# A state-space kernel with attention and routed experts: the last chunk of the state-space stage in two halves, and the expert loop's ScalarE and VectorE bodies in another order

## The chip, the cores and the metric

The kernel runs on one core of a Trainium2 chip. The metric is the device time of one execution in microseconds, the median of repeated runs.

## The reference

Three parts, in float32. `NCH` is 8 sequences, a row is 512 wide.

```python
dA = (1.0 + dtA / 2) / (1.0 - dtA / 2)
V = jnp.exp(jnp.log(dA)[:, :, None] * l)             # 256 channels, 64 states, 512 steps
K = 2.0 * jnp.einsum('chn,hnl->chl', Ct, V).real     # state-space part: h = K, (8, 256, 512)
h = jnp.concatenate([cls, h], axis=1)                # 8 x 257 tokens
h = h + attention(layernorm(h))                      # 16 heads, one key/value head, causal
x = layernorm(h)
scores = jnp.sqrt(jax.nn.softplus(x @ router_w.T))   # top 4 of 32 experts, normalised: probs
for e in range(32):                                  # inner width 256
    g, u = jnp.clip(x @ wg[e].T, -7, 7), jnp.clip(x @ wu[e].T, -7, 7)
    out += probs[:, e, None] * ((silu(g) * u) @ wd[e].T)
h = h + out + shared_expert(x)
```

## The kernel before

Four stages follow one another: `ssm_stage`, `attention_stage`, `route_stage`, `expert_stage`. A stage begins when all engines have reached the end of the one before. Every engine's program is written out by hand, with semaphores between them; nothing reorders it.

**State-space stage.** The 256 channels are two halves `p` of 128 index positions `i`, which lie with their 64 states on the 128 partitions. The positions are worked in `CHUNKS` = 8 chunks of `IC` = 16, in two sets of buffers by turns. For each chunk ScalarE copies the low powers into `ssm_v` and `ssm_q` (`copy_low`, L150 and L151); VectorE doubles them three times, eight instructions each time (L272 to L282), a `done` behind every group, which waits for its last instruction; TensorE multiplies (L320), which the trace shows as 128 matmuls a chunk; ScalarE copies PSUM into `ssm_c` (L177); SyncE stores it to DRAM (`ssm_rows`, L138, 128 partitions, runs of 256 bytes) and, when that has landed, loads it back into the token layout `H` in two transfers (L134, 16 partitions each). Behind the last chunk VectorE also computes `at_wl`, `at_ol` (L286, L287) and two additions on the cls row. SyncE waits for all loads before it leaves the stage.

**Expert stage.** The routed tokens lie sorted by expert in slots of 128 rows; 84 slots are used here. A step s works on one slot. The loop `Fori` runs over blocks of `UN` = 4 steps, n = 0 to 3, with a test at its head (`used`, L1599) that every engine reads from `slot_info`: branch, load and test are called the turn below. In step s, in program order:

- TensorE: first half of gate/up of slot s+1 into `ex_gu` (L1662, 4 matmul instructions in the trace), transposes of slot s's activations `ex_act` into `ex_ta` (L1691, 2), second half of gate/up s+1 (4), transposes of the gathered rows of slot s+2 into `ex_tx` (L1653, 4), down projection of slot s into `ex_y` (L1699, 4).
- ScalarE: silu of the clipped gate `ex_gc` into `ex_sil` (L1715), copy of `ex_ta` into `ex_actT` (L1717), scaling of `ex_y` by the rows' shares into `ex_ys` (L1721), which waits for `y_full`, `sent` and `share_ready`.
- VectorE: clips gate and up into `ex_gc` and `ex_uc` (L1740, L1741), multiplies `ex_sil` and `ex_uc` into `ex_act` (L1744), copies `ex_tx` into `ex_xT` for slot s+2 (`take_rows`, L1729). Two such copies stand ahead of the loop.
- GpSimd: the scatter of `ex_ys`, which adds to the output in DRAM (L1789); copies `ex_share` and `ex_sidx` (L1761, L1764) for later slots; then waits for `tx_taken` and `share_ready` and gathers the rows of slot s+6 (L1753, L1756).
- SyncE: loads the weights of slot s+5, 1.5 MB, where that slot is an expert's first (L1616); waits for the scatter of slot s and tells GpSimd and ScalarE (`landed`, `sent`).

`tx_full` counts what TensorE has transposed, `tx_taken` what VectorE has copied away.

## Time and profile before

| | us |
|---|---|
| median of 3 runs | 1200.99 (1200.95 to 1202.49) |
| the profiled execution | 1207.62 |
| its span | 1205.80 |
| TensorE matmul busy | 992.2 (82%) |
| TensorE weight load busy | 556.2 (46%) |
| VectorE busy | 594.5 (49%) |
| GpSimd busy | 385.3 (32%) |
| ScalarE busy | 306.7 (25%) |
| state-space stage, from the start to attention's first work | 172.1 |
| expert stage, from its first matmuls on | 662.8 to 1205.8 |

The span runs from the first to the last instruction of the core. Matmuls are pipelined and their ends are modelled, so TensorE's rows are best read start to start. In the timeline a row is start, duration, engine, line, operation, written tile <- read tiles, and in brackets the idle time ahead of it and what ended it. PE is TensorE, DVE VectorE, ACT ScalarE, POOL GpSimd, SPq the transfers that SyncE issues.

### The profile page before, as it was taken

What the parts mean: (1) busy time and instruction counts of PE and PEld (TensorE: products, weight loads), DVE (VectorE), ACT (ScalarE), POOL (GpSimd) and SP (SyncE); (2) the same over time, 40 slices, a digit from 0 to 9 for tenths busy, and PEclk for the clock granted to TensorE, in tenths of its full rate; (3) what the DMA queues carried; (4) which work ended last, traced back from release to release, by engine and by line L of the source; (5) the groups of instructions that cost most, each with busy time, mean ns of one, the idle gap of its engine ahead of it and who ended that gap; (6) DMA issues with size and microseconds to landing.
All of it is one profiled execution on the core that took longest, in us unless ns stands there. A gap on an engine that the chain in (4) does not pass through costs nothing. (4 is left out here: it accounts for less than half of the span.)

```text
span 1205.8 us, 19591 instructions
## 1 busy us (share of the span) xinstructions
PE 992.2 (82%) x4768; PEld 556.2 (46%) x4786; DVE 594.5 (49%) x1601; ACT 306.7 (25%) x595; POOL 385.3 (32%) x550
## 2 busy tenths in 40 slices
PE   0544337899999997488986899999999999999994
PEld 0334327676676653333434344444444444444442
DVE  7999952666666553619893222222322222222321
ACT  2011012444444332241031122222222222222221
POOL 0000012233332110200065355555545555455543
PEclk9876758899999988698998899999999999999998
DMA  4033322222222110100232567776786887765694
GB/s 159 1 71 72 86 53 53 55 56 56 54 56 55 35 24 2 62 19 1 95 142 75 164 141 193 192 175 161 194 240 139 248 244 183 201 140 141 141 278 92
DMA packets 59393, 137.07 MB, mean 114 GB/s; under 512 B 23328, under 2 KB 24992, under 8 KB 54576
## 3 DMA queue, kind: packets, MB, share of 16 engines
q1 hardware_dynamic: 40048, 89.35, 22.7%
q0 software_dynamic: 19296, 47.10, 20.3%
q8 instruction: 27, 0.44, 0.2%
q14 instruction: 22, 0.18, 0.1%
HBM read 176.21 MB, written 35.70 MB: 176 GB/s over the span
## 5 line engine op out<-in xcount | busy, mean ns | idle before, releaser
L1662 PE MATMUL ex_gu<-ex_wt,ex_xT 128*128 x680 | 324.0, 599 | 15.9 <-DVE ex_uc L1741 8.5
L1789 POOL DMA_INDIRECT out_dram<-ex_ys,ex_sidx x84 | 133.9, 1595 | 180.9 <-ACT ex_ys L1721 125.4
L1662 PEld LDWEIGHTS ex_gu<-ex_wt,ex_xT 128*128 128x128 f32 x680 | 121.5, 191 | 146.7 <-issue 146.7
L1729 DVE COPY ex_xT<-ex_tx 128x512 f32<-128x512 f32 x86 | 59.5, 692 | 250.9 <-PE ex_tx L1653 250.9
L1699 PE MATMUL ex_y<-ex_wt,ex_actT 128*128 x336 | 158.1, 593 | 0.0
L1721 ACT ACTIVATE ex_ys<-ex_y,ex_share 128x512 f32<-128x512 f32 x84 | 57.7, 687 | 294.3 <-PE ex_y L1699 287.3
L844 DVE CUSTOM_DVE_ANT_0 at_masked<-at_S,at_mask 128x129 f32<-128x129 f32 (+1 forms) x256 | 80.6, 352 | 68.6 <-PE at_S L530 68.2
L1756 POOL DMA_INDIRECT ex_xg<-x_rows,ex_gidx x90 | 90.6, 1007 | 73.5 <-POOL ex_gidx L1753 71.4
L320 PE MATMUL ssm_ps<-ssm_v,ssm_q 64*64 64x64 f32 x1024 | 47.9, 278 | 66.6 <-DVEq L283 66.6
L1744 DVE TENSOR_TENSOR ex_act<-ex_sil,ex_uc 128x256 f32<-128x256 f32 x84 | 36.2, 430 | 118.5 <-ACT ex_sil L1715 118.5
L320 PEld LDWEIGHTS ssm_ps<-ssm_v,ssm_q 64*64 64x64 f32 x1024 | 46.8, 187 | 68.4 <-DVEq L283 68.4
L1699 PEld LDWEIGHTS ex_y<-ex_wt,ex_actT 128*128 128x128 f32 x336 | 57.3, 190 | 40.2 <-issue 40.2
L972 POOL TENSOR_TENSOR at_cl<-at_watt,at_ch 128x512 fp32r<-128x512 f32 x16 | 20.5, 1279 | 171.6 <-ACT at_ch L688 171.6
L530 PE MATMUL at_S<-at_KS,at_QS 96*128 96x258 f32 x256 | 65.4, 336 | 9.8 <-DVE at_nmax L844 6.7
L1653 PEld LDWEIGHTS ex_tx<-ex_ident,ex_xg 128*128 128x128 f32 x344 | 43.2, 142 | 53.8 <-issue 53.8
L1182 PE MATMUL rt_p<-rt_xT,rt_sgu 128*128 128x512 f32 (+1 forms) x160 | 62.2, 548 | 5.3 <-DVE rt_uc L1357 4.6
L1761 POOL COPY ex_share<-ex_xg 128x1 f32 x86 | 65.8, 765 | 0.4 <-issue 0.4
L742 ACT ACTIVATE at_pt<-at_X 128x512 f32<-128x512 f32 x96 | 52.4, 595 | 50.6 <-PE at_X L554 34.0
L1764 POOL COPY ex_sidx<-slot_rows 128x1 uint32 (+1 forms) x85 | 64.7, 761 | 0.0
L1542 POOL TENSOR_SCALAR rt_rowsel<-rt_iota,rt_posf 128x128 bf16<-128x128 f32 x36 | 30.7, 876 | 102.4 <-DVE rt_posf L1477 102.4
L530 PEld LDWEIGHTS at_S<-at_KS,at_QS 96*128 96x128 f32 x256 | 46.0, 199 | 30.8 <-DVE at_nmax L844 17.3
L509 PE MATMUL at_G<-at_xh,at_wh 128*128 128x256 f32 x192 | 57.4, 299 | 3.0 <-DVE at_xl L834 3.0
(293 smaller groups left out, 1594.7 us busy)
## 6 DMA issues: line engine op xcount, KB each, us to landing
ex_wt<-in_wexp_dram SPq DMA_DIRECT2D x89, 1536.0 KB
at_QS<-at_qh SPq DMA_DIRECT2D x64, 128.0 KB, 2.3
x_rows<-rt_xa SPq DMA_DIRECT2D x16, 272.0 KB
ssm_rows<-ssm_c SPq DMA_DIRECT2D x8, 512.0 KB, 3.8
H<-ssm_rows SPq DMA_DIRECT2D x16, 256.0 KB, 3.9
at_QS<-at_ql SPq DMA_DIRECT2D x32, 128.0 KB, 2.3
out_dram<-H SPq DMA_DIRECT2D x16, 256.0 KB
at_watt<-in_watt_dram SPq DMA_DIRECT2D x1, 1536.0 KB, 8.5
```

What stands on the lines that cost most here:

```text
L320: last = nc.tensor.matmul(ps[n][h, i, :], qb[n][h, r, i].rearrange("q c a -> q (c a)"), vb[n][h, r, i, :], start=(r == 0), stop=(r == 1))
L530: M(S[k % 2][:, 0:NK], QS[0:STACK, b % 2, p, h // 4, h % 4, :], KS[0:STACK, b % 2, :], start=True, stop=True).then_inc(s_full, 1)
L844: V.tensor_tensor_reduce(masked[:, k % 2, 0:keys], S[k % 2][:, 0:keys], mask[:, 257 - keys:257], -1.0, 3.0e38, ALU.add, ALU.min, nmax[:, p ...
L1182: last = M(gu[m][:, 0:n], sgu[:, kc, 128 * m:128 * m + 128], xT[:, kc, 128 * tiles[0]:128 * tiles[0] + n], start=(kc == 0), stop=(kc == KC ...
L1662: last = M(gu[n % 2][:], xT[n % 2][:, kc, :], wt[:, bass.ds(base + kc * 2 * FF, 2 * FF)], start=(kc == 0), stop=(kc == KC - 1))
L1699: last = M(yb[n % 2][:], actT[:, c, :], wt[:, bass.ds(base + KC * 2 * FF + c * DM, DM)], start=(c == 0), stop=(c == FC - 1))
L1721: A.activation(ys[n][:], yb[n % 2][:], ACT.Copy, scale=share[:, n:n + 1]).then_inc(y_ready, 1)
L1729: V.tensor_copy(xT[n % 2][:].rearrange("p k t -> p (k t)"), tx[:]).then_inc(tx_taken, 1)
L1756: P.indirect_dma_start(xg[n % 4][:], None, T["x2"], bass.IndirectOffsetOnAxis(ap=gidx[n % 4][:], axis=0)).then_inc(gathered[n % 4], 16)
L1761: P.tensor_copy(share[:, n % 4:n % 4 + 1], xg[n % 4][:, bass.ds(expert + DM, 1)]).then_inc(share_ready, 1)
L1764: P.tensor_copy(sidx[n % UN][:], slot_rows[:, bass.ds(slot, 1)]).then_inc(sidx_ready, 1)
L1789: P.indirect_dma_start(T["acc"], bass.IndirectOffsetOnAxis(ap=sidx[n][:], axis=0), ys[n][:], None, compute_op=ALU.add).then_inc(scattered[ ...
```

## The change

In the state-space stage chunks become units: seven of 16 positions and two of 8. All engines loop over the nine units; a half unit uses the front of its buffers, packed. The `ssm_zq` factors are laid out so that each half finds its own in one piece, which makes four copies of two.

In the expert stage ScalarE runs silu of step n ahead of the scaling of step n-1, within a block of four; the block's last scaling stands at its end. VectorE copies `ex_tx` at the head of a step and no longer at its end, with one such copy ahead of the loop and not two. GpSimd's gather waits for `tx_full` and no longer for `tx_taken`.

```diff
@@ -62,6 +62,8 @@
     NI = 128
     IC = 16
     CHUNKS = NI // IC
+    HC = IC // 2
+    UNITS = [(ch, ch * IC, IC) for ch in range(CHUNKS - 1)] + [(CHUNKS - 1, NI - IC, HC), (CHUNKS - 1, NI - HC, HC)]
...
+        def factor(pair, u):
+
+            whole, size = pair[u % 2], UNITS[u][2]
+            if size == IC:
+                return whole[:]
+            if len(whole.shape) == 4:
+                return whole[:].rearrange("q r i b -> q (r i b)")[:, 0:2 * size * LB].rearrange("q (r i b) -> q r i b", r=2, b=LB)
+            return whole[:].rearrange("q r i c a -> q (r i c a)")[:, 0:2 * size * AC].rearrange("q (r i c a) -> q r i c a", r=2, c=NCH, a=LA)
...
-            def load_rows(ch):
-
-                sp.wait_ge(k_stored[ch % 2], 16 * (ch // 2 + 1))
-                i0 = ch * IC
+            def load_rows(u):
+
+                ch, i0, size = UNITS[u]
+                sp.wait_ge(k_stored[u % 2], 16 * (u // 2 + 1))
+                row = ch + CHUNKS * (i0 - ch * IC)
                 for p in range(2):
-                    sp.dma_start(tiles[ch:NI:CHUNKS, p], hs[p, i0:i0 + IC]).then_inc(h_loaded, 16)
-
-            for ch in range(CHUNKS):
-                sp.wait_ge(prod_taken, ch + 1)
-                sp.dma_start(rows[:, ch * IC:(ch + 1) * IC, :], kb[ch % 2]).then_inc(k_stored[ch % 2], 16)
-                load_rows(ch)
-            sp.wait_ge(h_loaded, 16 * 2 * CHUNKS)
+                    sp.dma_start(tiles[row:row + CHUNKS * size:CHUNKS, p] if row + CHUNKS * size <= NI else tiles[row:NI:CHUNKS, p],
+                                 hs[p, i0:i0 + size]).then_inc(h_loaded, 16)
+
+            for u, (ch, i0, size) in enumerate(UNITS):
+                sp.wait_ge(prod_taken, u + 1)
+                sp.dma_start(rows[:, i0:i0 + size, :], kb[u % 2][:, 0:size]).then_inc(k_stored[u % 2], 16)
+                load_rows(u)
...
+            def copy_low(u):
+
+                _, i0, size = UNITS[u]
+                if u >= 2:
+                    act.wait_ge(prod_ready, u - 1)
+                nc.scalar.copy(factor(vb, u)[:, :, :, 0:LOW], v0[:, :, i0:i0 + size, :]).then_inc(low_copied, 1)
+                nc.scalar.copy(factor(qb, u)[:, :, :, :, 0:1], q0[:, :, i0:i0 + size, :].unsqueeze(4)).then_inc(low_copied, 1)
...
+                nc.scalar.copy(zq[:].rearrange("q k z h i -> q (k z) h i")[:, :, 0:CHUNKS - 1, IC * r:IC * r + IC],
+                               z[:, 6:9].rearrange("q k z (h i) -> q (k z) h i", i=IC)[:, :, 0:CHUNKS - 1]).then_inc(zq_ready, 1)
+                nc.scalar.copy(zq[:].rearrange("q k z h (s r i) -> q (k z) h s r i", s=2, r=2)[:, :, CHUNKS - 1, :, r],
+                               z[:, 6:9].rearrange("q k z (h s i) -> q (k z) h s i", s=2, i=HC)[:, :, CHUNKS - 1]).then_inc(zq_ready, 1)
...
+            for u, (ch, i0, size) in enumerate(UNITS):
+                n = u % 2
+                act.wait_ge(prod_ready, u + 1)
+                if u >= 2:
+                    act.wait_ge(k_stored[n], 16 * (u // 2))
+                nc.scalar.copy(kb[n][:, 0:size], ps[n][:, 0:size]).then_inc(prod_taken, 1)
+                if u + 2 < len(UNITS):
+                    copy_low(u + 2)
...
+            for u, (ch, i0, size) in enumerate(UNITS):
+                v, q = factor(vb, u), factor(qb, u)
+                first = 2 * (i0 - ch * IC)
+                dve.wait_ge(low_copied, 2 * u + 2)
+                if u == 0:
+                    dve.wait_ge(zq_ready, 4)
...
+            for u, (ch, i0, size) in enumerate(UNITS):
+                n = u % 2
+                v, q = factor(vb, u), factor(qb, u)
+                pe.wait_ge(powers_ready, u + 1)
+                if u >= 2:
+                    pe.wait_ge(prod_taken, u - 1)
+                for i in range(size):
                     for p in range(2):
                         h = slice(64 * p, 64 * p + 64)
                         for r in range(2):
-                            last = nc.tensor.matmul(ps[n][h, i, :], qb[n][h, r, i].rearrange("q c a -> q (c a)"), vb[n][h, r, i, :],
+                            last = nc.tensor.matmul(ps[n][h, i, :], q[h, r, i].rearrange("q c a -> q (c a)"), v[h, r, i, :],
...
@@ -1707,18 +1724,27 @@
                 act.sem_inc(ta_taken, TA_SEED)
                 act.sem_inc(y_ready, Y_SEED)
                 act.sem_inc(sent, SENT_SEED)
+
+                def silu(n, s):
+                    act.wait_ge(gate_ready, s + 1)
+                    A.activation(sil[:], gc[:], ACT.Silu).then_inc(silu_ready, 1)
+
+                def scale_rows(n, s):
+                    act.wait_ge(y_full, s + 1 + W_SEED)
+                    act.wait_ge(sent, s + 1)
+                    act.wait_ge(share_ready, s + 1)
+                    A.activation(ys[n][:], yb[n % 2][:], ACT.Copy, scale=share[:, n:n + 1]).then_inc(y_ready, 1)
+
                 with act.Fori(0, ITERS) as it:
                     with used(act, it):
                         for n in range(UN):
                             s = it * UN + n
-                            act.wait_ge(gate_ready, s + 1)
-                            A.activation(sil[:], gc[:], ACT.Silu).then_inc(silu_ready, 1)
+                            silu(n, s)
+                            if n > 0:
+                                scale_rows(n - 1, s - 1)
                             act.wait_ge(ta_full, s + 1)
                             A.copy(actT[:].rearrange("p c t -> p (c t)"), ta[:, 0:FF]).then_inc(ta_taken, 1)
-                            act.wait_ge(y_full, s + 1 + W_SEED)
-                            act.wait_ge(sent, s + 1)
-                            act.wait_ge(share_ready, s + 1)
-                            A.activation(ys[n][:], yb[n % 2][:], ACT.Copy, scale=share[:, n:n + 1]).then_inc(y_ready, 1)
+                        scale_rows(UN - 1, it * UN + UN - 1)
 
             @block.vector
             def _(dve):
@@ -1731,18 +1757,17 @@
                 dve.sem_inc(tx_taken, TX_SEED)
                 dve.sem_inc(gu_taken, GU_SEED)
                 take_rows(0, 1)
-                take_rows(1, 2)
                 with dve.Fori(0, ITERS) as it:
                     with used(dve, it):
                         for n in range(UN):
                             s = it * UN + n
+                            take_rows(n + 1, s + 2)
                             dve.wait_ge(gu_full, s + 1)
                             V.tensor_scalar(gc[:], gu[n % 2][:, 0:FF], -ALPHA, ALPHA, ALU.max, ALU.min).then_inc(gate_ready, 1)
                             V.tensor_scalar(uc[:], gu[n % 2][:, FF:2 * FF], -ALPHA, ALPHA, ALU.max, ALU.min).then_inc(gu_taken, 1)
                             dve.wait_ge(gu_taken, s + 2)
                             dve.wait_ge(silu_ready, s + 1)
                             V.tensor_tensor(act_[:], sil[:], uc[:], ALU.mult).then_inc(act_ready, 1)
-                            take_rows(n + 2, s + 3)
 
             @block.gpsimd
             def _(pool):
@@ -1767,13 +1792,13 @@
                     gather(n, n, n)
                 pool.wait_ge(gathered[0], 16)
                 take_share(0, 0)
-                pool.wait_ge(tx_taken, 1 + TX_SEED)
+                pool.wait_ge(tx_full, 1)
                 pool.wait_ge(share_ready, 1)
                 gather(4, 0, 4)
                 pool.wait_ge(gathered[1], 16)
                 take_share(1, 1)
                 take_rows_index(0, 0)
-                pool.wait_ge(tx_taken, 2 + TX_SEED)
+                pool.wait_ge(tx_full, 2)
                 pool.wait_ge(share_ready, 2)
                 gather(5, 1, 5)
                 with pool.Fori(0, ITERS) as it:
@@ -1796,7 +1821,7 @@
                             pool.wait_ge(landed, s + 1)
                             pool.sem_inc(pool_turn, 1)
                             take_rows_index(s + 1, n + 1)
-                            pool.wait_ge(tx_taken, s + 3 + TX_SEED)
+                            pool.wait_ge(tx_full, s + 3)
                             pool.wait_ge(share_ready, s + 3)
                             pool.sem_inc(pool_turn, 1)
                             gather(s + 6, n + 2, s + 6)
```

ScalarE, the head of the expert loop before: a block's test, step 0 and the start of step 1. In brackets what an instruction waits for.

```order
L1714 ISA
L1715 ACTIVATE ex_sil<-ex_gc 128x256 [waits ex_gate_ready]
L1717 COPY ex_actT<-ex_ta 128x256 [waits ex_ta_full]
L1718 REGISTER_ALU
L1721 ACTIVATE ex_ys<-ex_y,ex_share 128x512 [waits ex_share_ready,ex_sent,ex_y_full]
L1714 REGISTER_ALU
L1715 ACTIVATE ex_sil<-ex_gc 128x256 [waits ex_gate_ready]
L1717 COPY ex_actT<-ex_ta 128x256 [waits ex_ta_full]
L1718 REGISTER_ALU
```

The same place in the changed kernel, up to step 2:

```order
L1729 ISA
L1730 ACTIVATE ex_sil<-ex_gc 128x256 [waits ex_gate_ready]
L1746 COPY ex_actT<-ex_ta 128x256 [waits ex_ta_full]
L1729 REGISTER_ALU
L1730 ACTIVATE ex_sil<-ex_gc 128x256 [waits ex_gate_ready]
L1733 REGISTER_ALU
L1736 ACTIVATE ex_ys<-ex_y,ex_share 128x512 [waits ex_share_ready,ex_sent,ex_y_full]
L1746 COPY ex_actT<-ex_ta 128x256 [waits ex_ta_full]
L1729 REGISTER_ALU
L1730 ACTIVATE ex_sil<-ex_gc 128x256 [waits ex_gate_ready]
L1733 REGISTER_ALU
L1736 ACTIVATE ex_ys<-ex_y,ex_share 128x512 [waits ex_share_ready,ex_sent,ex_y_full]
```

silu of the next step stands ahead of the scaling `ex_ys`; the copy of `ex_ta` now follows the scaling of the step before.

VectorE, the body of the expert loop before, two steps:

```order
L1740 TENSOR_SCALAR ex_gc<-ex_gu 128x256 [waits ex_gu_full]
L1741 TENSOR_SCALAR ex_uc<-ex_gu 128x256
L1742 REGISTER_ALU
L1744 TENSOR_TENSOR ex_act<-ex_sil,ex_uc 128x256 [waits ex_silu_ready,ex_gu_taken]
L1728 REGISTER_ALU
L1729 COPY ex_xT<-ex_tx 128x512 [waits ex_tx_full]
L1740 TENSOR_SCALAR ex_gc<-ex_gu 128x256 [waits ex_gu_full]
L1741 TENSOR_SCALAR ex_uc<-ex_gu 128x256
L1744 TENSOR_TENSOR ex_act<-ex_sil,ex_uc 128x256 [waits ex_silu_ready,ex_gu_taken]
L1728 REGISTER_ALU
L1729 COPY ex_xT<-ex_tx 128x512 [waits ex_tx_full]
```

In the changed kernel, from the same test on:

```order
L1755 COPY ex_xT<-ex_tx 128x512 [waits ex_tx_full]
L1765 REGISTER_ALU
L1766 TENSOR_SCALAR ex_gc<-ex_gu 128x256 [waits ex_gu_full]
L1767 TENSOR_SCALAR ex_uc<-ex_gu 128x256
L1770 TENSOR_TENSOR ex_act<-ex_sil,ex_uc 128x256 [waits ex_silu_ready,ex_gu_taken]
L1754 REGISTER_ALU
L1755 COPY ex_xT<-ex_tx 128x512 [waits ex_tx_full]
L1766 TENSOR_SCALAR ex_gc<-ex_gu 128x256 [waits ex_gu_full]
L1767 TENSOR_SCALAR ex_uc<-ex_gu 128x256
L1770 TENSOR_TENSOR ex_act<-ex_sil,ex_uc 128x256 [waits ex_silu_ready,ex_gu_taken]
```

The copy into `ex_xT` now leads a step, so that the turn lies ahead of it and not between it and `ex_gc`.

SyncE, the stores and loads of the last two chunks before:

```order
L138 DMA ssm_rows<-ssm_c 128x16x64
L134 DMA H<-ssm_rows 16x8x512 x2
L138 DMA ssm_rows<-ssm_c 128x16x64
L134 DMA H<-ssm_rows 16x8x512 x2
```

In the changed kernel, the last three units:

```order
L152 DMA ssm_rows<-ssm_c 128x16x64
L147 DMA H<-ssm_rows 16x8x512 x2
L152 DMA ssm_rows<-ssm_c 128x8x64
L147 DMA H<-ssm_rows 8x8x512 x2
L152 DMA ssm_rows<-ssm_c 128x8x64
L147 DMA H<-ssm_rows 8x8x512 x2
```

The last chunk's store and pair of loads became two of each, half as large; the loads write 8 partitions each.

## Rows read from the trace of the kernel before

**Rows 1.** The page's 40 slices: the granted TensorE clock in tenths of full speed.

```profile
PEclk9876758899999988698998899999999999999998
```

**Rows 2.** Timeline, one ordinary step of the expert loop (start, us, engine, line, operation, tiles).

```profile
907.75 0.42 DVE L1740 TENSOR_SCALAR ex_gc<-ex_gu 128x256 f32<-128x256 f32 x1
...
908.66 1.88 PE L1662 MATMUL ex_gu<-ex_wt,ex_xT 128*128 x4
...
908.86 0.69 ACT L1721 ACTIVATE ex_ys<-ex_y,ex_share 128x512 f32<-128x512 f32 x1 [3.50 <-PE ex_y L1699]
...
909.45 0.41 ACT L1715 ACTIVATE ex_sil<-ex_gc 128x256 f32<-128x256 f32 x1
...
909.96 0.42 DVE L1744 TENSOR_TENSOR ex_act<-ex_sil,ex_uc 128x256 f32<-128x256 f32 x1 [1.46 <-ACT ex_sil L1715]
...
910.53 0.41 PE L1691 MATMUL ex_ta<-ex_ident,ex_act 128*128 128x128 f32 x2
...
910.78 1.88 PE L1662 MATMUL ex_gu<-ex_wt,ex_xT 128*128 x4
...
912.50 0.60 PE L1653 MATMUL ex_tx<-ex_ident,ex_xg 128*128 128x128 f32 x4
```

**Rows 3.** Timeline, the expert step behind a turn of the loop.

```profile
798.76 1.98 PE L1662 MATMUL ex_gu<-ex_wt,ex_xT 128*128 x4 [0.46 <-DVE ex_uc L1741]
...
799.35 0.42 ACT L1715 ACTIVATE ex_sil<-ex_gc 128x256 f32<-128x256 f32 x1 [0.32 <-issue]
...
800.58 0.38 PE L1691 MATMUL ex_ta<-ex_ident,ex_act 128*128 128x128 f32 x2
...
800.79 1.88 PE L1662 MATMUL ex_gu<-ex_wt,ex_xT 128*128 x4
```

**Rows 4.** Timeline, the expert step in which TensorE waited for weights.

```profile
1180.00 1.98 PE L1662 MATMUL ex_gu<-ex_wt,ex_xT 128*128 x4 [1.34 <-DMA ex_wt<-in_wexp_dram]
...
1181.82 0.38 PE L1691 MATMUL ex_ta<-ex_ident,ex_act 128*128 128x128 f32 x2
```

**Rows 5.** Timeline, the end of the state-space stage.

```profile
140.88 5.46 PE L320 MATMUL ssm_ps<-ssm_v,ssm_q 64*64 64x64 f32 x128 [8.55 <-DVEq L283]
140.91 1.15 DVE L272 TENSOR_TENSOR ssm_products<-ssm_q,ssm_zq 128x256 f32<-128x256 f32 x2
...
154.37 0.68 DVE L282 TENSOR_TENSOR ssm_v<-ssm_products 128x512 f32<-128x512 f32 x1
...
155.16 6.72 PE L320 MATMUL ssm_ps<-ssm_v,ssm_q 64*64 64x64 f32 x128 [8.82 <-DVEq L283]
...
161.91 1.01 ACT L177 COPY ssm_c<-ssm_ps 128x1024 f32<-128x1024 f32 x1 [14.53 <-PE ssm_ps L320]
162.95 0.37 SPq L138 DMA_DIRECT2D ssm_rows<-ssm_c  x1
166.79 1.18 SPq L134 DMA_DIRECT2D H<-ssm_rows  x2
172.10 0.30 ACT L752 CAST at_identb<-at_ident 128x128 bf16<-128x128 f32 x1 [9.17 <-PEq L73]
```

**Rows 6.** Writers of `ex_ys`: count, ns min/median/max, first and last start.

```profile
L1721 ACT ACTIVATE ex_ys<-ex_y,ex_share x84: 687/687/691, 682.3 to 1192.1; 128x512 f32<-128x512 f32 x84
```

**Rows 7.** Groups by line and shape, VectorE, state-space stage (busy us, mean ns).

```profile
L279 DVE TENSOR_TENSOR ssm_q<-ssm_products 128x128 f32<-128x128 f32 x8 | 3.2, 398 | 0.3
...
L281 DVE TENSOR_TENSOR ssm_v<-ssm_products 128x128 f32<-128x128 f32 x8 | 2.3, 282 | 0.0
```

**Rows 8.** DMA issues by tile: count, KB each, median us to landing.

```profile
ssm_rows<-ssm_c SPq DMA_DIRECT2D x8, 512.0 KB, 3.8
H<-ssm_rows SPq DMA_DIRECT2D x16, 256.0 KB, 3.9
...
ssm_par<-in_ssm_par_dram SPq DMA_DIRECT2D x1, 256.0 KB, 2.6
```

**Rows 9.** Timeline, TensorE's first matmuls of the expert stage.

```profile
668.82 5.86 PE L1662 MATMUL ex_gu<-ex_wt,ex_xT 128*128 x8 [4.92 <-issue]
```

45 lines of the change are left out of this document (9 added, 36 removed).

## The prediction

> **What bounds the kernel now.** I read the page's slices first, then the timeline of the state-space tail, then one ordinary step of the expert loop and the two kinds of step that differ from it. All times are of one execution, 1207.62 us with a span of 1205.80; the median of the three timed runs is 1200.99, 6.6 us lower. I work out differences in the profiled execution and take them off the median.
>
> The granted clock stands near the full 2.4 GHz in the last 17 slices, which are the expert stage [rows 1]; this stage is over 40% of the span. In an ordinary expert step [rows 2] TensorE runs four gate/up matmuls from 908.66, two transposes of the activations from 910.53, four gate/up matmuls from 910.78, row transposes from 912.50. The second group needs 1.72 us from its start to the next work (910.78 to 912.50). The first needs 1.87. The missing 0.15 is a wait: ScalarE sits from before 908.86 on the finished `ex_y`, scales the rows, and only then, at 909.45, runs silu, although its input `ex_gc` was ready at 907.75 + 0.42 = 908.17. VectorE's product ends at 909.96 + 0.42 = 910.38, exactly when TensorE wants it (908.66 + 1.72 = 910.38), and the way from VectorE through the semaphore to the weight load is the 0.15. No view puts it down as idle time, because the modelled ends of the matmuls cover it.
>
> Two places show a step without it. At each turn of the loop (one step in four) TensorE starts late from its own turn, and the product is ready in time: 798.76 to 800.58 is 1.82, of which 0.10 is the longer first matmul of that group (1.98 against 1.88), so 1.72; and the transposes to the next group take 0.21, not the 0.25 of the ordinary step [rows 2, 3]. In the one step where TensorE waited 1.34 us for weights, the group again takes 1.82 [rows 4]. So a step with silu in time should be shorter by 0.15 + 0.03 = 0.18 us (I take 0.03 of the 0.04 for rounding).
>
> The state-space stage ends in a chain [rows 5]: VectorE's powers of the last 16 channels (140.91 to 155.05), TensorE's 128 small matmuls (155.16 to 161.88), ScalarE's copy (161.91), the store (162.95), the two loads (166.79), and the attention stage's first work at 172.10. Nothing else runs late there.
>
> **Expert stage, silu ahead of the row scaling.** Added and removed: nothing on TensorE. On ScalarE silu(n) moves ahead of the scaling of n-1. It can start at 908.2 and end at 908.6, before `ex_y` is complete at 908.86, so the scaling is not delayed, and the product is ready 1.2 us before TensorE asks. 84 steps [rows 6] less 21 at a turn less the one that waited for weights are 62 steps: 62 x 0.18 = **-11.2 us**. Ends: 62 x 0.15 = -9.3 if only the bubble goes; 0 if something else is late by the same amount. What is next: `ex_xT` is copied in the shadow of the four `ex_y` matmuls, and its place is tied to TensorE's own order, so a faster step does not press it.
>
> At the turn nothing is gained. ScalarE's scaling of step 3 now stands just ahead of the turn, as it did, and silu(0) behind it: 799.35, with the product in time as before. TensorE's own turn (0.46 idle and 0.10 for the slower first matmul) has the same instructions: 0.
>
> **VectorE's loop body turned by one.** The row copy moves from the end of a step to the head of the next, so VectorE's turn falls into its wait for `ex_tx` and no longer between the copy and `ex_gc`. At a turn `ex_gc` came 0.5 us late, but silu there waits for ScalarE's own turn, so this hides: 0. In the very first step it does not: silu there follows `ex_gc`. I take -0.2 for it. One row copy less at the end costs and gives nothing.
>
> **GpSimd waits for `tx_full` in place of `tx_taken`.** Its gather may go 0.7 us earlier, the length of a row copy, but the same instruction also waits for the `ex_share` copy, which GpSimd itself has just begun. Cover gone, the gather still has some four steps before TensorE needs it: 0.
>
> **What the faster steps press on.** The one weight load that came late [rows 4] hangs on scatters landing and on the loads ahead of it, not on TensorE. The five ordinary steps before it would put TensorE there 5 x 0.18 = 0.9 us sooner. Ends 0 and +0.9, and I take **+0.8**, since the chain ahead of that load is mostly transfers.
>
> **State-space stage, last chunk in two.** VectorE issues 24 more instructions of half the size. The 24 of the last chunk took 14.14 us for 10,752 columns; a column costs (684 - 282)/384 = 1.05 ns by L281's two sizes [rows 5, 7] (0.68 us is the 512 column one), so 11.3 us, leaving 2.9, or 0.12 each. Part of that is not fixed: the strided forms are dearer by the column (398 ns against 282 for 128 columns [rows 7]), which halves with them, about 0.6 us. So between +2.2 and +2.9, taken **+2.3**: the last powers at 157.35, the first half's at about 149.1. ScalarE must have refilled the buffer for the second half by 149.1; it is free from the previous chunk's copy at about 147.4 and needs under 1 us: no wait.
> TensorE then has 64 matmuls where 128 took 6.72 us in this place and 5.46 one chunk earlier, at a higher granted clock: 3.4 or 2.7 [rows 5]. I take 3.4, the same place: **-3.4**.
> ScalarE's copy halves from 1.01: **-0.4**. The store halves to 256 KB. Its 512 KB take 3.8 us; 256 KB over 128 partitions took 2.6 for `ssm_par` [rows 8]. Ends -1.2 and 0; I take **-0.9**, since runs of 256 bytes stay.
> The two loads halve too. By bytes alone, between the same rows, they could save 1.2. But 256 KB into 16 partitions take 3.9 us where 256 KB into 128 take 2.6 [rows 8], so what counts is bytes per partition, and those stay: each load fills 8 partitions where it filled 16. I take **0**. The Trainium skill, DMA: Bandwidth & Descriptors, section "Why a DMA increments its semaphore by 16 and not by 1", says that a transfer is spread over the largest number of engines, up to 16, that divides the outermost dimension; by it 8 rows use 8 engines and the sum is the one above, where a pure count of bytes would make it 1.2 us lower; the 3.9 us into 16 partitions agree with it as far as one size can.
> Extra work hidden: four `ssm_zq` copies for two, while VectorE builds low powers; the first half's store and loads, done under the second half's powers; `at_wl`, `at_ol` and the cls additions, which move 2.3 us later and still end by about 164.5, ahead of the loads.
> Sum of the stage: 2.3 - 3.4 - 0.4 - 0.9 = **-2.4**. Ends: +2.9 - 2.7 - 0.4 = -0.2, and 2.2 - 3.4 - 0.4 - 1.2 - 1.2 = -4.0. Attention starts behind a barrier, so it moves whole; its ramp from the low clock may fall by up to 1 us either way.
>
> **Sum.** -11.2 - 0.2 + 0.8 - 2.4 = -13.0. Against 1207.62 that is 1194.6; against the median, **1188.0 us**.
>
> **The rivals.**
> A. The bubble has another owner (a fixed cost of switching to the transposes), and the expert stage keeps its pace. Then only the tail gains: 1201.0 - 2.6 = 1198.4. For it: no view shows the wait as one. Against it: the 1.82 groups, where the same switch costs nothing.
> B. The tail gains nothing, because the second half's matmuls, store and loads behave as their dear ends: 1201 - 10.6 = 1190.4. For it: the fixed costs are seen only from afar.
> C. Slower. The step is already near what weight loads and scatters allow. They then hold the old pace, and TensorE waits for weights at expert switches with idle time long enough that its clock falls. At the stage's start, after 4.92 us of idle, eight matmuls took 5.86 us, where at 0.43 each they need 3.6 [rows 9]: 2.3 us a time. With the 1.34 of the late load that is 3.6 a switch. It decides from four such switches on (4 x 3.6 = 14.4 against 13.0 gained); five of the 32 experts give 1201 - 13 + 18 = 1206. Against it: only one step waits for weights at all now, and 1.34 us did not cost the clock there.
> D. The change does not do what it says: no reordering by a scheduler stands between this code and the engines, so silu is ahead. The tail's halves could still be serial, if ScalarE's refill is late; that is within B.
>
> **How the numbers follow.** The forecast case 0.78, B 0.08, A 0.09, C 0.03, and 0.02 for no change at all. About 0.2% (2.4 us) is what a measurement of this kernel can tell from none; A is just beyond that bound and half of it would read as the same. Faster 0.91, same 0.06, slower 0.03. The expert term alone may be 9.3 and the tail 0.2 to 4.0: 1184.5 to about 1192. The range that holds 8 in 10 is 1184.5 to 1192.0; A and C are left out.
>
> **What would show it.** In ordinary steps the first gate/up group takes 1.72 us to the transposes and silu stands ahead of the scaling; scalings are 5.81 us apart where they were 5.99, and about 6.55 at turns as before. The last scaling comes 10 to 11 us closer to the first. The late weight load stalls about 2 us. In the tail the last matmuls start near 157.3, the last store at 160.7 to 161.4, attention's first work near 169.7. I am wrong if the first group still takes 1.87, if the `ex_ys` wait moves into TensorE, or if several steps wait for weights.

## The result and the profile after

The changed kernel takes 1197.37 us (median of 8 runs, 1191.88 to 1201.18) where the kernel before took 1204.03 on the same chip (8 runs, 1200.95 to 1210.36). The ratio is 0.9937, with a 95% interval of 0.9908 to 0.9966. A second set gave 1195.96 against 1205.32 (10 and 29 runs), ratio 0.9926 (0.9897 to 0.9954). It is faster, by 7 to 9 us. The forecast was 13 us and 1188.0, with a range up to 1192.0, so the sign was right and the size was not.

Of the 9.4 us between 1188.0 and 1197.4, 3.0 lie in the starting point: the forecast's difference was taken off 1200.99, the median of the first three runs, and over 8 and 29 runs the kernel before has medians of 1204.0 and 1205.3. The other 6.3 are in the sum, and the profile shows where.

The page of the changed kernel, its span and the granted clock in 40 slices:

```profile
span 1198.4 us, 19604 instructions
...
PEclk9767658899999988698999899999999999999997
```

The clock is that of [rows 1] to within a tenth in a few early slices. An ordinary step of the expert loop, timeline (start, us, engine, line, operation, tiles):

```profile
907.93 0.42 DVE L1766 TENSOR_SCALAR ex_gc<-ex_gu 128x256 f32<-128x256 f32 x1
...
908.38 0.42 ACT L1730 ACTIVATE ex_sil<-ex_gc 128x256 f32<-128x256 f32 x1 [2.84 <-DVE ex_gc L1766]
908.84 1.88 PE L1679 MATMUL ex_gu<-ex_wt,ex_xT 128*128 x4
908.89 0.43 DVE L1770 TENSOR_TENSOR ex_act<-ex_sil,ex_uc 128x256 f32<-128x256 f32 x1 [0.22 <-ACT ex_sil L1730]
909.04 0.69 ACT L1736 ACTIVATE ex_ys<-ex_y,ex_share 128x512 f32<-128x512 f32 x1 [0.25 <-PE ex_y L1716]
910.55 0.38 PE L1708 MATMUL ex_ta<-ex_ident,ex_act 128*128 128x128 f32 x2
910.77 1.88 PE L1679 MATMUL ex_gu<-ex_wt,ex_xT 128*128 x4
```

This is the forecast step. silu starts 0.03 us after `ex_gc` is complete, the product is ready at 909.32, 1.2 us before TensorE uses it, and the first gate/up group takes 1.71 us to the transposes (908.84 to 910.55) where it took 1.87 [rows 2]. The transposes to the next group take 0.22 where they took 0.25. All 63 ordinary steps are 5.81 us apart.

The writers of `ex_ys`, first and last start:

```profile
L1736 ACT ACTIVATE ex_ys<-ex_y,ex_share x84: 687/687/688, 679.8 to 1180.5; 128x512 f32<-128x512 f32 x84
```

From the first scaling to the last it is 500.7 us, 9.1 less than the 509.8 of [rows 6]. The 63 ordinary steps gave 12.6 (11.2 from the shorter step, 1.4 from a wait for weights that isn't there), and 3.6 came back in the 20 steps behind a turn, whose median went from 6.54 to 6.72 us. From the last scaling to the end of the span it is 17.9 us, where it was 13.7: 4.2 came back there too.

The end of the state-space stage, timeline:

```profile
148.96 3.58 PE L337 MATMUL ssm_ps<-ssm_v,ssm_q 64*64 64x64 f32 x64 [2.21 <-DVEq L299]
...
157.35 3.73 PE L337 MATMUL ssm_ps<-ssm_v,ssm_q 64*64 64x64 f32 x64 [4.81 <-DVEq L299]
...
161.12 0.59 ACT L193 COPY ssm_c<-ssm_ps 128x512 f32<-128x512 f32 x1 [7.96 <-PE ssm_ps L337]
161.73 0.37 SPq L152 DMA_DIRECT2D ssm_rows<-ssm_c  x1
...
164.31 1.20 SPq L147 DMA_DIRECT2D H<-ssm_rows  x2
169.34 0.30 ACT L769 CAST at_identb<-at_ident 128x128 bf16<-128x128 f32 x1 [7.63 <-PEq L75]
```

Read against [rows 5], start to start: VectorE's powers end 2.19 later (157.35 against 155.16). TensorE to ScalarE takes 3.77 and not 6.75 (-2.98), the copy to the store 0.61 and not 1.04 (-0.43), the store to the loads 2.58 and not 3.84 (-1.26), the loads to attention 5.03 and not 5.31 (-0.28). The sum is -2.76.

So the span's 7.4 us are, to rounding: -2.8 in the state-space stage, +0.2 from there to the first scaling, -9.1 in the steps, and +4.2 at the end.

### The profile page after: what moved, and what is told of

Its sections match the earlier page's. It is cut to its first block and busy times, and to the rows that moved or that the text cites. A ratio compares the mean times of both kernels' runs of the same rounds, so it can differ in the third digit from the quotient of the medians.

```text
span 1198.4 us, 19604 instructions
## 1 busy us (share of the span) xinstructions
PE 984.1 (82%) x4768; PEld 564.3 (47%) x4786; DVE 594.2 (50%) x1624; ACT 314.3 (26%) x600; POOL 385.7 (32%) x550
## 5 line engine op out<-in xcount | busy, mean ns | idle before, releaser
L337 PE MATMUL ssm_ps<-ssm_v,ssm_q 64*64 64x64 f32 x1024 | 50.4, 287 | 63.3 <-DVEq L299 63.3
L1730 ACT ACTIVATE ex_sil<-ex_gc 128x256 f32<-128x256 f32 x84 | 35.0, 417 | 209.5 <-DVE ex_gc L1766 202.6
```

The costliest lines, as they stand in the source:

```text
L337: last = nc.tensor.matmul(ps[n][h, i, :], q[h, r, i].rearrange("q c a -> q (c a)"), v[h, r, i, :], start=(r == 0), stop=(r == 1))
```

## The experiments

### Which part brings what

`ssm_only` takes the state-space part alone, `exp_only` the expert part alone, `act_only` of the expert part ScalarE's new order alone, and `dvepool_only` the rest of the expert part (VectorE's turned body and GpSimd's wait).

```diff
 ssm_only:     state-space stage as changed, expert_stage as before
 exp_only:     state-space stage as before, expert_stage as changed
 act_only:     before, with
+                            silu(n, s)
+                            if n > 0:
+                                scale_rows(n - 1, s - 1)
 dvepool_only: before, with
-                take_rows(1, 2)
...
+                            take_rows(n + 1, s + 2)
...
-                            take_rows(n + 2, s + 3)
...
-                            pool.wait_ge(tx_taken, s + 3 + TX_SEED)
+                            pool.wait_ge(tx_full, s + 3)
```

> The state-space part of the change alone, the expert stage as before. If the tail's gain of 2.8 us carries through to the end: attention's first work at 169.3 (172.1 before), expert steps as before (5.99, turns 6.55), and the time 2 to 3 us under before. Rival: the gain is given back by the low clock at the start of attention or by waits further on, and the time is within 1 us of before.

> silu ahead of the row scaling on ScalarE alone; VectorE, GpSimd and the state-space stage as before. If silu's place is the owner of the 0.18 us bubble: ordinary steps 5.81 apart, turns 6.73 (the 0.18 is given back there), scalings 0 to 83 about 500.7 us apart where they were 509.8. Rival: VectorE's turned body has a part in it, then ordinary steps stay above 5.81 or turns differ from 6.73.

> VectorE's turned loop body and GpSimd's other semaphore alone. If they hide: ordinary steps 5.99, turns 6.55, first scaling at most 0.2 us earlier. Rival: the turned body is what made turns longer by 0.18 (VectorE's test now falls elsewhere), then turns are 6.73 here with ordinary steps at 5.99.

> Only the expert stage of the change, the state-space stage as before. Theory (both parts stand by themselves): attention begins at 171 to 172.5 us as before, steps 5.81 and 6.73, and the time is that of the changed kernel plus 1 to 3 us: ratio to before 0.994 to 0.997. Rival (the state-space part gives nothing that lasts): the time of the changed kernel, within 0.5 us.

| kernel | median us | ratio to before (95%) | ordinary step | behind a turn | last scaling to end |
|---|---|---|---|---|---|
| before | 1204.2 | | 5.99 | 6.54 | 13.7 |
| ssm_only | 1206.87 | 1.0011 (0.9986 to 1.0035) | 5.99 | 6.52 | 16.9 |
| act_only | 1196.47 | 0.9929 (0.9907 to 0.9951) | 5.81 | 6.66 | 13.6 |
| dvepool_only | 1207.45 (one run) | | 5.99 | 6.53 | 16.7 |
| exp_only | 1198.98 | 0.9950 (0.9926 to 0.9974) | 5.81 | 6.71 | 13.7 |
| changed, second set | 1195.96 | 0.9926 (0.9897 to 0.9954) | 5.81 | 6.71 | 13.8 |

The steps are medians of the differences between scaling starts in each profile. The ratios of the first three kernels are to 18 runs of the kernel before on their chip (1204.24), those of the last two to 29 runs on another (1205.32). ScalarE's order alone brings the whole of the 0.18 us per step. VectorE's and GpSimd's edits bring nothing to the steps, as forecast; for the time there is one run. The turns of `act_only` are 6.66 and not the 6.73 that were expected; `light_load` below, with both parts of the change in it, has 6.66 as well, so nothing is read from the difference.

The state-space part alone shows no gain in time: its interval reaches from -1.7 to +4.2 us, which leaves out the 2 to 3 us that were expected. In the second set `exp_only`, which lacks it, is 3.0 us slower than the changed kernel, within the 1 to 3 us that were expected, but the two intervals overlap. The profiles do show attention earlier. In nine with the new stage attention starts at 169.1 to 170.0, mean 169.4; in five with the old one at 170.3 to 172.1, mean 171.2. The gain there is 1.8 us. What the rest varies by can hide it: from attention's start to the first scaling it is 505.6 to 510.9 us over thirteen profiles (`light_load`, which fills its buffers there, left out).

The last column takes two values, about 13.7 and about 17, and `ssm_only` and `dvepool_only`, with the old steps, have the larger one too. So it isn't the faster step that makes the end longer. It is taken up below.

### The steps behind a turn

The three rows of one turn, before (timeline, GpSimd and TensorE):

```profile
1137.30 1.59 POOL L1789 DMA_INDIRECT out_dram<-ex_ys,ex_sidx  x1 [1.08 <-SPq L1638]
...
1139.85 1.88 PE L1699 MATMUL ex_y<-ex_wt,ex_actT 128*128 x4
1142.19 1.98 PE L1662 MATMUL ex_gu<-ex_wt,ex_xT 128*128 x4 [0.46 <-DVE ex_uc L1741]
```

The same in the changed kernel:

```profile
1128.18 1.59 POOL L1814 DMA_INDIRECT out_dram<-ex_ys,ex_sidx  x1 [0.90 <-SPq L1655]
...
1130.55 1.88 PE L1716 MATMUL ex_y<-ex_wt,ex_actT 128*128 x4
...
1133.06 1.98 PE L1679 MATMUL ex_gu<-ex_wt,ex_xT 128*128 x4 [0.62 <-issue]
...
1134.87 0.38 PE L1708 MATMUL ex_ta<-ex_ident,ex_act 128*128 128x128 f32 x2
```

From the `ex_y` matmuls to the next gate/up group it is 2.51 us and was 2.34. Ahead of that group TensorE's queue reads two numbers from `slot_info`, the offsets of the weights of this slot and the next. The first of these reads at this turn, by the source line (count, duration in ns min/median/max, start), before and after:

```profile
L1657 PEldq TENSOR_LOAD <-slot_info x1: 663/663/663, 1140.0 to 1140.0; - x1
```

```profile
L1674 PEldq TENSOR_LOAD <-slot_info x1: 819/819/819, 1130.7 to 1130.7; - x1
```

The median of all 106 reads is 0.30 us in both. (The trace gives starts to the hundredth, used below: 1139.95 and 1130.66.) The one at a turn is longer, and it ends at the same distance from the start of GpSimd's scatter in both kernels: before, 1139.95 + 0.66 is 3.31 us behind 1137.30; after, 1130.66 + 0.82 is 3.30 behind 1128.18. TensorE reaches the turn 0.18 us sooner after that scatter (2.37 where it was 2.55), because the gap that the change removed lay between the two; the read takes that much longer (0.16). What looked like a fixed cost of the turn was partly a wait for GpSimd. 18 of the 20 turns are like this one: a read takes 0.64 to 0.70 us before and 0.82 to 1.04 after, and ends 3.3 to 3.4 us behind the scatter. At the last turn the reads are short in both profiles (0.31 to 0.38), and the step takes 6.45 in both. The one turn left (6.86 and 6.99) has short reads and waits for `ex_act`.

The 3.3 us are not a rule for all reads, though. For the next slot's offset, one step on, reads that begin about 2.0 us behind a scatter take 0.3 to 0.5 us, and most of those at 2.1 to 2.2 take 0.8 to 1.0 and end at 2.9 to 3.2. They cost nothing there: those steps are 5.99 and 5.81 like the rest.

The first test, `before_latepool`, put one more GpSimd copy ahead of the gather, which starts 3.0 us behind the scatter, 0.3 before the read ends:

```diff
 before_latepool: before, with
                             pool.sem_inc(pool_turn, 1)
+                            P.tensor_copy(spare[:], slot_rows[:, 0:1])
                             gather(s + 6, n + 2, s + 6)
```

> The kernel before with one more small copy on GpSimd (about 0.2 us) ahead of every gather. Theory: at a turn TensorE's read of its slot table cannot finish until GpSimd's gather has started (it ends 0.30 us after that start at every turn), so a gather 0.2 us later makes turns longer by about 0.2 (6.55 to 6.7 or more) and leaves ordinary steps at 5.99. Rival: the turn is a fixed cost of TensorE's own and grew for another reason; then turns stay at 6.55.

It gave 1199.66 us (one run), turns of 6.52 us, and the read still ended 3.3 us behind the scatter. The extra copy moved the gather by only 0.06 us, so it decided little; it gave the gather no support. The next pair of kernels asks two things: what the read costs if the scatter has few rows, and what the turn costs without the read. (`small_scatter` leaves 112 of the 128 rows of each block's third step out of the output; it ran once.)

```diff
 small_scatter: the changed kernel, with
+                            rows = 16 if n == 2 else 128
                             P.indirect_dma_start(T["acc"],
-                                                 bass.IndirectOffsetOnAxis(ap=sidx[n][:], axis=0), ys[n][:],
+                                                 bass.IndirectOffsetOnAxis(ap=sidx[n][0:rows], axis=0), ys[n][0:rows],
 after_base: the changed kernel, with
-                        base = weights(it * UN)
                         for n in range(UN):
...
+                            if n == 0:
+                                base = weights(s)
                             pe.wait_ge(ta_taken, s + 2)
                             pe.wait_ge(y_ready, s + 1)
```

> The changed kernel, but the scatter-add of the third step of each block sends 16 of its 128 rows (the other 112 rows of that step are left out of the output). The scatter that lies beside TensorE's read at the turn is the one of this third step: it begins 3.3 us before the read ends. Theory (GpSimd's scatter, while it makes its descriptors, holds up the read): with 16 rows the read takes 0.30 us again instead of 0.83, and the steps behind a turn take 6.2 to 6.45 us instead of 6.73. Rival (the gather that follows it, or TensorE's own loading of code, holds the read): read 0.8 us and 6.7 us as before. Ordinary steps stay 5.81 under both.

> The changed kernel with one thing moved: TensorE's read of the weights' offset for the y matmuls of a block's first step stands just ahead of these matmuls and no longer at the head of the block. Ordinary steps stay 5.81 us. In the changed kernel the 20 steps behind a turn of the blocks take 6.73 us (6.55 before) and the read at the head ends 3.3 us after GpSimd's scatter of the step before has begun, as in every kernel so far. Theory 1 (the read waits out the scatter, and TensorE stands behind it): at the head only the read for the next slot is left, it still ends at scatter + 3.3 at the latest, or it falls behind it and is short, and TensorE's turn shrinks; the bound is then ScalarE, whose scaling of the last step stands in front of its own turn and of silu: turns 6.3 to 6.5 us, 4 to 8 us off the time. Rival (the turn is TensorE's branch and fetch, not the read): the steps stay at 6.7 us and the time within 0.2%. Second rival: the read that is left takes the same 0.83 us, and only 0.1 to 0.2 us each is won, 2 to 4 us.

`small_scatter`, the same turn, and its read:

```profile
1125.35 1.35 POOL L1815 DMA_INDIRECT out_dram<-ex_ys,ex_sidx  x1 [1.81 <-ACT ex_ys L1736]
```

```profile
1127.70 1.88 PE L1716 MATMUL ex_y<-ex_wt,ex_actT 128*128 x4
...
1129.66 1.98 PE L1679 MATMUL ex_gu<-ex_wt,ex_xT 128*128 x4
...
1131.75 0.41 PE L1708 MATMUL ex_ta<-ex_ident,ex_act 128*128 128x128 f32 x2
```

```profile
L1674 PEldq TENSOR_LOAD <-slot_info x1: 297/297/297, 1127.8 to 1127.8; - x1
```

The read begins at the same distance behind the scatter (2.49 us) and takes 0.30 where it took 0.82. `ex_y` to gate/up is 1.96 us where it was 2.51. So the scatter holds the read up, and with it TensorE. The scatter's row had ended before the long read began (1128.18 + 1.59 = 1129.77 against 1130.66). The Trainium skill, Perfetto Trace Analysis, section "DMA Instruction — SWDGE (GPSIMD)", says that such a row ends when the descriptors are made, not when the data has moved. The trace agrees: by its DMA packets the 128 rows of this scatter move from 2.2 to 4.3 us behind its start, beside the read. But they need not be what holds it: at two reads of ordinary steps in the changed kernel (894.37 and 1015.41 us) no row of the scatter had moved yet, a weight load being in front, and they took 0.79 and 0.88 us. What in the scatter holds the read stays open; 16 rows have less of everything. The gather is out: here it starts 2.77 us behind the scatter and the read ends 0.02 us after that, not 0.3.

But the step became only 0.27 us shorter (6.45), not 0.55. The gate/up group now takes 2.09 us to the transposes where it took 1.81: silu at the turn is late, and the product with it. `after_base`, a turn, shows the same from the other side:

```profile
1125.50 1.88 PE L1717 MATMUL ex_y<-ex_wt,ex_actT 128*128 x4
...
1127.22 1.93 PE L1679 MATMUL ex_gu<-ex_wt,ex_xT 128*128 x4
1127.42 0.69 ACT L1737 ACTIVATE ex_ys<-ex_y,ex_share 128x512 f32<-128x512 f32 x1 [3.50 <-PE ex_y L1717]
1128.43 0.42 ACT L1731 ACTIVATE ex_sil<-ex_gc 128x256 f32<-128x256 f32 x1 [0.32 <-issue]
...
1128.95 0.45 DVE L1771 TENSOR_TENSOR ex_act<-ex_sil,ex_uc 128x256 f32<-128x256 f32 x1 [1.89 <-ACT ex_sil L1731]
...
1129.55 0.41 PE L1707 MATMUL ex_ta<-ex_ident,ex_act 128*128 128x128 f32 x2 [0.39 <-DVE ex_act L1771]
```

Gate/up now follows `ex_y` after 1.72 us, so nothing of TensorE's turn is left on the path. ScalarE is the next: it scales, takes its own turn (0.32 of idle), and starts silu 1.01 us after it started the scaling, though `ex_gc` had long been there. The product ends at 1129.40, and TensorE stands 0.39 us idle for it. The turn is 6.45 us here too. In TensorE's groups over the expert stage (line, tiles, count | busy, mean ns | idle before, releaser) the wait has moved from the one line to the other. The changed kernel, then `after_base`:

```profile
L1679 PE MATMUL ex_gu<-ex_wt,ex_xT 128*128 x671 | 318.6, 597 | 13.0 <-issue 11.9 <-DVE ex_xT L1755 0.9
```

```profile
L1707 PE MATMUL ex_ta<-ex_ident,ex_act 128*128 128x128 f32 x168 | 32.6, 276 | 7.9 <-DVE ex_act L1771 7.9
```

`after_base` ran in 1191.67 us (4 runs), ratio 0.9899 (0.9869 to 0.9929). The last kernel here removes both. ScalarE's scaling of a block's last step moves behind the first silu of the next block; a dummy scaling with cleared inputs stands in front of the first.

```diff
 after_best: after_base, with
                             silu(n, s)
-                            if n > 0:
-                                scale_rows(n - 1, s - 1)
+                            scale_rows((n - 1) % UN, s - 1)
...
-                        scale_rows(UN - 1, it * UN + UN - 1)
+                scale_rows(UN - 1, turns(act) * UN - 1)
```

> The changed kernel with both things that are late at a turn moved: TensorE's read of the offset stands just ahead of the y matmuls, and ScalarE scales the last step of a block behind the silu of the next block's first step, as it does for all the other steps. Ordinary steps stay 5.81. Theory: with ScalarE's turn between two scalings it is covered, and TensorE's turn is a few tenths of a us: the steps behind a turn 5.85 to 6.2 us instead of 6.73, 10 to 17 us off the steps; the end of the kernel may give 0 to 4 us back, since landings then have no slack to catch up in. Time 1180 to 1187. Rival (the turn is bound by something of TensorE's own, its branches and code, that isn't moved): turns 6.5 to 6.7, time within 0.4% of the changed kernel. Rival 2 (the scatters become the bound, each waiting for the landing of the one before): ordinary steps lengthen to 5.9 or more, and half the gain is gone.

A step behind a turn in `after_best`:

```profile
1113.19 0.42 ACT L1733 ACTIVATE ex_sil<-ex_gc 128x256 f32<-128x256 f32 x1 [2.84 <-DVE ex_gc L1771]
...
1113.65 1.93 PE L1680 MATMUL ex_gu<-ex_wt,ex_xT 128*128 x4
...
1113.85 0.69 ACT L1739 ACTIVATE ex_ys<-ex_y,ex_share 128x512 f32<-128x512 f32 x1 [0.25 <-PE ex_y L1718]
...
1115.42 0.38 PE L1708 MATMUL ex_ta<-ex_ident,ex_act 128*128 128x128 f32 x2
```

silu stands ahead of the scaling here too, and the steps behind a turn have a median of 5.87 us (5.81 to 6.00). The time is 1180.92 us (6 runs, 1178.31 to 1182.78) against 1203.28, ratio 0.9811 (0.9786 to 0.9836): faster than the kernel before by 22 us and than the changed one by some 15. In the profile the 20 turns give 17.3 us against the changed kernel's first profile and the last step takes 0.5 more, its scaling standing behind the loop. The end is the larger of the two described next (17.3 us from the last scaling). The expectation's 5.85 to 6.2 us and 1180 to 1187 hold.

### The end of the kernel

In the last steps each scatter waits for the one before to land, since each may add to the same rows. In the changed kernel's first profile (timeline, the scatters of steps 79, 80 and 83 and the scalings of steps 80 and 83):

```profile
1158.12 1.59 POOL L1814 DMA_INDIRECT out_dram<-ex_ys,ex_sidx  x1 [1.79 <-ACT ex_ys L1736]
...
1163.05 0.69 ACT L1736 ACTIVATE ex_ys<-ex_y,ex_share 128x512 f32<-128x512 f32 x1 [0.25 <-PE ex_y L1716]
...
1168.97 1.63 POOL L1814 DMA_INDIRECT out_dram<-ex_ys,ex_sidx  x1 [6.84 <-issue]
...
1180.48 0.69 ACT L1736 ACTIVATE ex_ys<-ex_y,ex_share 128x512 f32<-128x512 f32 x1 [3.50 <-PE ex_y L1716]
...
1186.28 1.59 POOL L1814 DMA_INDIRECT out_dram<-ex_ys,ex_sidx  x1 [1.63 <-SPq L1655]
```

Scatter 80 goes 10.85 us after scatter 79, and 5.2 us after its rows were scaled. The next three, each released by SyncE's note of the landing before it, follow at 5.89, 5.77 and 5.65 us, about the pace of TensorE's steps, so the lag stays to the end: 5.8 us from the last scaling to its scatter, and 12.1 from there. The changed kernel a second time:

> The changed kernel itself a second time, for a second profile and more executions. Both theories: ordinary steps 5.81 us, steps behind a turn 6.7, attention begins at 169 to 171 us. The end is open: the time from the last scaling to the end is about 17 to 18 us without a wait for weights at the last step if the last weight load is carried beside scatter 79 again, and about 13.7 with a wait of 1.3 us if not. Median within 1194 to 1200.

```profile
1155.81 1.59 POOL L1814 DMA_INDIRECT out_dram<-ex_ys,ex_sidx  x1 [1.79 <-SPq L1655]
...
1162.59 1.59 POOL L1814 DMA_INDIRECT out_dram<-ex_ys,ex_sidx  x1 [2.76 <-ACT ex_ys L1736]
...
1167.76 1.98 PE L1679 MATMUL ex_gu<-ex_wt,ex_xT 128*128 x4 [0.96 <-DMA ex_wt<-in_wexp_dram]
...
1179.68 0.69 ACT L1736 ACTIVATE ex_ys<-ex_y,ex_share 128x512 f32<-128x512 f32 x1 [3.50 <-PE ex_y L1716]
...
1181.34 1.59 POOL L1814 DMA_INDIRECT out_dram<-ex_ys,ex_sidx  x1 [1.68 <-SPq L1655]
```

Here scatter 80 goes 0.9 us after its rows were scaled, 6.8 behind 79. TensorE waits 0.96 us for weights after that, and the last scatter follows the last scaling by 1.7 us: 13.8 to the end. The same program has two courses. Either the last weight load (1.5 MB) is issued late, and TensorE mostly waits for it, as in [rows 4]; or it is issued early, is carried while scatter 79 is under way, and the scatters are 4 us late. Net of the wait, the second course costs about 3 us here.

The ten profiles of kernels whose last loads and scatters are whole and in the old order fall into these two without exception. In five (`before`, `act_only`, `exp_only`, `before_latepool`, `after_again`) the load is issued 1.8 to 2.6 us after scatter 79, and the end is 13.6 to 13.8 us; TensorE waits 0.96 to 1.9 us for weights, only in `before_latepool` not at all. In the other five (`ssm_only`, `dvepool_only`, `after`, `after_base`, `after_best`) it is issued from 0.2 before scatter 79 to 1.0 after, nothing waits for weights, and the end is 16.7 to 17.9. The DMA packets of the traces show why. In the first five the rows of scatter 79 move from 2.2 us behind its start, and the load's follow at 3.7 or later. In the second five the load's rows (12 KB each) begin 0.8 to 2.0 us behind the scatter's start, and the scatter's own (2 KB) only 5.0 to 5.5 us behind it.

To change the load itself, `light_load` moves a sixteenth of each weight load issued in the third step of a block, the last one among them, after filling all buffers once. Experts loaded there are computed with other weights.

```diff
 light_load: the changed kernel, with
-                            load(it * UN + n + AHEAD, n + AHEAD)
+                            load(it * UN + n + AHEAD, n + AHEAD, WCOLS // 16 if n == 2 else WCOLS)
...
+                sp.wait_ge(filled, 16 * WBUF)
```

> The changed kernel, but of the weight loads that are issued in the third step of each block only a sixteenth is moved (96 KB of 1.5 MB), so experts whose first slot falls there are computed with the wrong weights; all eight weight buffers are filled once ahead of the loop, which makes the start of the expert stage longer by 50 to 80 us and has nothing to do with what is asked. The last load of the program is among those cut. Theory (that load's transfer holds back the scatters of steps 79 and 80, and since landings come at TensorE's pace from there, the lag is never made up): the time from the last scaling to the end is 13.4 to 13.9 us instead of 17.9, scatter 79 lands about 5 us after its issue instead of 9.8, and no wait for weights at the last step. Rival (the faster steps alone outrun the scatters, whose landings can't come closer than about 5.8 us): the tail stays at 16 to 18 us.

The last scaling and its scatter:

```profile
1212.29 0.69 ACT L1741 ACTIVATE ex_ys<-ex_y,ex_share 128x512 f32<-128x512 f32 x1 [3.50 <-PE ex_y L1721]
1213.82 1.59 POOL L1819 DMA_INDIRECT out_dram<-ex_ys,ex_sidx  x1 [1.75 <-ACT ex_ys L1741]
```

The span is 1226.0, so it ends 13.7 us after the last scaling, and no wait for weights stands there either. No scatter of the whole stage starts more than 2.6 us behind its scaling, where in the changed kernel seven start over 3 us behind. Its last load is issued 2.0 us after scatter 79, though, which by the ten profiles is the good course anyway, and the kernel also cuts other loads. So it fits the load as the cause, but the ten profiles and their packets carry the argument. (It ran once; its 1227.76 us contain the filling.) The Trainium skill, DMA: Bandwidth & Descriptors, section "Queues, rings and completion order", says that an engine takes packets in turn from each queue that it has work for, a whole packet of several descriptors at a time. A scatter beside a load would then land late, as it does: 9.79 us after its start and not 4.92.

If the last load were issued earlier still, it should be through ahead of scatter 79, and both courses end well. SyncE waits for a landing one step later:

```diff
 after_land: the changed kernel; best_land: after_best; each with
-                            sp.wait_ge(scattered[n], it * 16 + 16)
-                            sp.sem_inc(landed, 1)
-                            sp.sem_inc(sent, 1)
+                            for m in ([n - 1] if n else []) + ([n] if n == UN - 1 else []):
+                                sp.wait_ge(scattered[m], it * 16 + 16)
+                                sp.sem_inc(landed, 1)
+                                sp.sem_inc(sent, 1)
```

> The changed kernel, but SyncE waits for the landing of a scatter one step later, behind the issue of the next weight load (at the end of a block it waits for both), so each weight load is issued a step earlier against the landings. The output is the same. Theory (the last load, issued only when scatter 77 has landed, is carried beside scatter 79 and makes it late): load 83 is issued about 6 us earlier, scatter 79 lands in under 8 us instead of 9.8, and the end after the last scaling is 13.7 to 15.5 us instead of 17.9; 2 to 4 us off the time, against the changed kernel on this chip. Rival (the loads are bound by their own transfers, back to back from the first of the last five): the last load ends no more than 2 us earlier, tail 16 to 18, time within 0.2% of the changed kernel.

> The version with both moves at the turn (ScalarE's scaling behind the next silu, TensorE's read ahead of the y matmuls) and SyncE's landing wait one step later. Theory: all steps 5.81 to 5.85 and the end 13.7 to 15.5 instead of 17.3: 1176 to 1180 us. Rival (loads bound by their own transfers): as without the later wait, 1180 to 1182.

Both expectations failed. `after_land` took 1201.57 us (12 runs), ratio 0.9978 (0.9955 to 1.0001), 5.6 us worse than the changed kernel in the same set, and `best_land` 1195.22 (6 runs), ratio 0.9921 (0.9891 to 0.9950), by the ratios 13 us worse than without the edit. Scaling and scatter of step 80 in `after_land`:

```profile
1163.68 0.69 ACT L1737 ACTIVATE ex_ys<-ex_y,ex_share 128x512 f32<-128x512 f32 x1 [0.25 <-PE ex_y L1717]
1168.07 1.59 POOL L1815 DMA_INDIRECT out_dram<-ex_ys,ex_sidx  x1 [5.29 <-issue]
```

Scatter 80 is late again: it starts 4.4 us behind the start of its scaling, and the end is 18.1 us. In the whole stage 38 scatters start over 3 us behind their scaling, the worst 8.4, where it was seven and 6.0. TensorE waits once for weights in the middle of the stage, 2.6 us in `after_land` and 7.8 in `best_land`. The gate/up group of `best_land` over the stage:

```profile
L1681 PE MATMUL ex_gu<-ex_wt,ex_xT 128*128 x675 | 319.9, 596 | 8.7 <-DMA ex_wt<-in_wexp_dram 7.8 <-DVE ex_xT L1759 0.9
```

At the end of the stage the rival that the expectation named was right in kind. In `after_land` load 83 is issued at 1152.35 us, 6.4 ahead of scatter 79, as meant. But it stands behind two loads issued in the 6 us before it, and by the DMA packets the rows of the three move back to back: 1147.3 to 1152.9, 1152.9 to 1158.0, 1158.0 to 1163.0. Those of scatter 79, issued at 1158.76, move from 1164.1 on. So the load is still carried beside the scatter.

SyncE's wait for a landing ahead of each load also kept the loads off the scatters. That without it scatters are late in many places is shown; that they are so because loads meet more of them is argued from the end and wasn't followed through the stage.

## Why the prediction was wrong

- **What bounds the step, and the silu order: right.** The gap of 0.15 + 0.03 us was where the forecast put it, and all 63 ordinary steps are at 5.81, where all but the one that waited for weights were at 5.99. The 62 steps of the sum give 11 us, as forecast, and `act_only` gives them by itself. Rival A is out.
- **"TensorE's own turn ... has the same instructions: 0": this step failed.** The instructions are the same, but one of them, the read of the offset, was held up by GpSimd's scatter, and took longer the sooner it began behind it. It measured +0.18 a turn, +3.5 us over 20. That alone takes the sum from -13.0 to -9.5, a ratio of 0.992, and both measured intervals hold it; that of -13.0 is 0.989, and neither holds it. The range had no end for it. The idle time ahead of gate/up [rows 3] was taken as fixed because no view named an owner that could move.
- **"0" for ScalarE's turn: right, as long as TensorE is later.** It is the next bound, 0.27 us behind: `small_scatter` and `after_base` both stop at 6.45, as do the last turns before and after, where the read is short.
- **The late weight load, "+0.8": mis-sized, and the price was looked for in the wrong place.** In the changed kernel's first profile there is no wait for weights and the end is 4.2 us longer; in its second the step with the wait is 1.2 us longer than an ordinary one (1.4 before) and the end is as before. In `act_only` and `exp_only`, with the same faster steps, it is 1.7 and 2.1 us longer, 0.3 and 0.7 more than before. So +0.8 was near one of the things that can happen, and not what the changed kernel showed. The landings behind the last scaling were in no term at all.
- **State-space stage, -2.4: right in kind, somewhat too large.** Part by part, forecast against the profile: VectorE +2.3 and +2.19, TensorE -3.4 and -2.98, ScalarE -0.4 and -0.43, the store -0.9 and -1.26 (just past its end of -1.2), the loads 0 and -0.28. The one profile gives -2.76; nine against five give -1.8, inside the ends of -0.2 and -4.0, so rival B, no gain in the tail, is out by the profiles, though not by the times. The loads of half the size took 0.28 us less to attention and not 1.2. By the rule of the Trainium skill that was weighed there (DMA: Bandwidth & Descriptors, section "Why a DMA increments its semaphore by 16 and not by 1") 8 rows use half the engines, and the trace agrees more with it than with a count of bytes.
- **VectorE's body and GpSimd's wait: right at nothing**, by `dvepool_only`. The -0.2 of the first step can't be resolved: from TensorE's first work of the stage to the first scaling it is 19.5 us before and 19.1 and 21.5 in two profiles after.
- **Rival C did not come.** Steps hold 5.81 with loads and scatters as they are, and 5.87 at turns in `after_best`. `best_land` shows what it would look like: one wait of 7.8 us for weights. (The price in the rival was a little low: eight matmuls at 0.43 need 3.4 us and not 3.6.)
- **The starting median.** The median of three runs lay 3.0 us under that of 8 and 4.3 under that of 29. A difference of 13 us was predicted for a kernel whose runs span 1199 to 1210; the time itself should have had a wider range for that. Taken off 1200.99, the measured 9.4 and 6.7 us would give 1191.6 and 1194.3.

## What to carry to other kernels

A cost that stays the same from step to step need not be fixed: before an idle time is carried over unchanged, see whether its end keeps a constant distance to something on another engine (here the read at a turn ended 3.3 us behind a scatter, whether it began 2.65 or 2.48 us behind it). Where one engine's gap is closed, look at every place that repeats less often, the turn of the loop above all, and ask which engine is next there: this kernel had 0.85 us a turn to give with two owners; moving one gave 0.27, moving both gave it all, and with the change's own 7 to 9 us it comes to 22. And the time from the last matmul to the end is a chain of landings of its own; a transfer that starts just ahead of one that others wait for may cost more there than one that comes late.
